# A mixture of experts whose token rows are gathered by one-hot matrix products instead of through DRAM

## The edit

In the second mixture, y is no longer stored to DRAM and no rows are fetched from there. VectorE builds, for each tile, a one-hot matrix (hot) from the distance between each token's slot and each position (far), and TensorE makes the transposed tile directly as eight accumulated products of y (stationary) and hot, one for each 128 tokens. Gate and up come through the ring of the first mixture, padded from 352 to 384 columns, and are the stationary side, three products each; the turn of the hidden tile falls away. The tiles' experts are worked out ahead of the slots, and the table, which now only the scatter needs, is made in the first step of the loop. Some buffers move to other places in the shared region.

```diff
+F2_PAD = -(-F2 // P) * P
...
-            sp.dma_start(g2_sb[:, :, :], gate2).then_inc(sem("g2_in"), 16)
-            sp.dma_start(u2_sb[:, :, :], up2).then_inc(sem("u2_in"), 16)
...
+            def weights_in(k):
+                n, F = (TILES1, F1) if k == 0 else (TILES2, F2_PAD)
+                sp.wait_ge(sem("tile_expert"), k + 1)
+                for s in range(n):
...
+                    if k or s >= WR:
+                        sp.wait_ge(sem("up_ps"), TILES1 * k + max(s - WR + 1, 0))
+                    for ring, weights in ((g_ring, (gate1, gate2)[k]), (u_ring, (up1, up2)[k])):
+                        sp.dma_start(ring[:, s % WR, 0:F],
...
-            tokens_out(0)
-            weights_in()
+            tokens_out()
+            weights_in(0)
             results_in(0, TILES1)
-            tokens_out(1)
+            weights_in(1)
             results_in(1, TILES2)
...
# GpSimd
                 if k == 0:
-                    pool.wait_ge(sem("zeroed"), 32)
-                pool.wait_ge(sem(f"y_out{k}"), 16 * B * (2 - k))
-                pool.wait_ge(sem("row_from"), k + 1)
-                for s in range(XR):
-                    fetch(s)
+                    pool.wait_ge(sem("zeroed"), 16)
+                    pool.wait_ge(sem("y_out"), 32 * B)
+                    pool.wait_ge(sem("row_from"), 1)
+                    for s in range(XR):
+                        fetch(s)
...
-                    if s + XR < n:
+                    if k == 0 and s + XR < n:
                         fetch(s + XR)
...
# TensorE
                 def tile_T(s):
-                    pe.wait_ge(sem(f"xsl{s % XR}"), 16 * turns(k, s, XR))
                     if s >= 1:
                         pe.wait_ge(sem("xslT"), s + s0)
-                    pe.transpose(bank[0][:, 0:P], xsl[:, s % XR, :], ident).then_inc(sem("xT_ps"), 1)
+                    if k == 0:
+                        pe.wait_ge(sem(f"xsl{s % XR}"), 16 * (s // XR + 1))
+                        ins = pe.transpose(bank[0][:, 0:P], xsl[:, s % XR, :], ident)
+                    else:
+                        pe.wait_ge(sem("hot"), s + 1)
+                        for t in range(NT):
+                            ins = mm(bank[0][:, 0:P], y[:, t, :], hot[:, s % 2, t, :], start=t == 0, stop=t == NT - 1)
+                    ins.then_inc(sem("xT_ps"), 1)
...
-                    else:
-                        for j, (m, done) in enumerate(((g2_sb, "gate_ps"), (u2_sb, "up_ps"))):
-                            mm(bank[4 + 2 * odd + j][:, 0:F], xslT[:, odd, :],
-                               m[:, bass.ds(e, 1), :].rearrange("p a f -> p (a f)")).then_inc(sem(done), 1)
-
-                def turn(s, odd):
+                    before = -(-(TILES1 - s % WR) // WR) if k else 0
+                    pe.wait_ge(sem(f"weights{s % WR}"), 32 * (before + s // WR + 1))
+                    for j, (ring, done) in enumerate(((g_ring, "gate_ps"), (u_ring, "up_ps"))):
+                        for c in range(FC):
+                            ins = mm(bank[4 + 2 * odd + j][:, c * P:c * P + P],
+                                     ring[:, s % WR, c * P:c * P + P], xslT[:, odd, :])
+                        ins.then_inc(sem(done), 1)
...
                 def step(s, odd):
                     if s + 1 < n:
                         tile_T(s + 1)
...
+                    if k == 1 and s == 0:
+                        table()
+                    if s >= 1:
+                        down(s - 1, 1 - odd, experts[s - 1])
                     if s + 1 < n:
                         gate_up(s + 1, 1 - odd, experts[s + 1])
...
+                if k == 1:
+                    keep_warm(14, 6)
+                pe.wait_ge(sem("tile_expert"), k + 1)
...
# VectorE
+                if k == 1:
+                    tiles_experts()
...
+                def one_hot(s):
+                    if s >= 2:
+                        dve.wait_ge(sem("xT_ps"), s + (s0 - 1))
+                    dve.tensor_scalar(hot[:, s % 2, :, :], far[:, :, :], float(P * s), None, ALU.is_equal)\
+                        .then_inc(sem("hot"), 1)
+
+                if k == 1:
+                    link(tt(far[:, :, :], over(slotf[:, 0:NT], P), along(w("iota"), NT), ALU.subtract))
+                    one_hot(0)
+                    one_hot(1)
...
                     if s < n:
                         hidden(s, s % 2)
+                    if k == 1 and s == 0:
+                        dve.wait_ge(sem("table_ps"), 2)
+                        rows_to()
+                    if k == 1 and s + 2 < n:
+                        one_hot(s + 2)
+                    if s >= 1:
+                        result(s - 1)
```

More of the change, by code:

```diff
@@ L99, in row @@
             return rows[:, o:o + n]
-        g1_ring = sb("g1_ring", [P, WR, F1])
-        u1_ring = sb("u1_ring", [P, WR, F1])
+        g_ring = sb("g_ring", [P, WR, F1])
+        u_ring = sb("u_ring", [P, WR, F1])
         d1_sb = sb("d1_sb", [P, E1, 4, D])
-        g2_sb = sb("g2_sb", [P, E2, F2])
-        u2_sb = sb("u2_sb", [P, E2, F2])
         ident, ones = w("ident"), w("ones")
@@ L217, in build @@
         tile_expert = sb("tile_expert", [1, TILES1], mybir.dt.int32)
-        pile = region([P, E1, E1], restart=True)
+        at[0] = 7680
+        pile = region([P, E1, E1])
         place = region([P, NT, 8])
@@ L226, in build @@
         hh = region([P, 2, F1])
-        hT = region([P, 2, F1])
         xslT = region([P, 2, D])
@@ L230, in build @@
         ysl = region([P, YR, D])
-        assert at[0] <= 5 * NT * D
+        far = region([P, NT, P])
+        hot = region([P, 2, NT, P])
+        assert at[0] <= 7680
         got = arena[:, 0:2 * NT * D].rearrange("p (t j d) -> p t j d", j=2, t=NT)
@@ L312, in _, with tokens_out @@
             sp.dma_start(d1_sb[:, :, :, :], down1).then_inc(sem("d1_in"), 16)
-            sp.dma_start(g2_sb[:, :, :], gate2).then_inc(sem("g2_in"), 16)
-            sp.dma_start(u2_sb[:, :, :], up2).then_inc(sem("u2_in"), 16)
             sp.dma_start(d2_sb[:, :, :, :], down2).then_inc(sem("d2_in"), 16)
             sp.wait_ge(sem("zeros"), 1)
[L318 to L323, removed]
+            sp.dma_start(token_rows[0:1, :], zeros[:, :]).then_inc(sem("zeroed"), 16)
+            def tokens_out():
+                rows_of = token_rows[1:1 + 2 * TOKENS, :].rearrange("(t p j) d -> j p t d", j=2, p=P)
                 for b in range(B):
-                    sp.wait_ge(sem("y"), NT * (3 + 2 * k) + TPB * (b + 1))
-                    for j in range(J):
+                    sp.wait_ge(sem("y"), NT * 3 + TPB * (b + 1))
+                    for j in range(2):
                         sp.dma_start(rows_of[j, :, TPB * b:TPB * b + TPB, :], y[:, TPB * b:TPB * b + TPB, :])\
-                            .then_inc(sem(f"y_out{k}"), 16)
+                            .then_inc(sem("y_out"), 16)
             def results_in(k, n):
@@ L336, in results_in @@
                     sp.dma_start(got[:, t:t + 2, 0:J, :], rows_of[:, t:t + 2, :, :]).then_inc(sem(f"got{t // 2}"), 16)
-            def weights_in():
-                sp.wait_ge(sem("tile_expert"), 1)
-                for s in range(TILES1):
+            def weights_in(k):
+                n, F = (TILES1, F1) if k == 0 else (TILES2, F2_PAD)
+                sp.wait_ge(sem("tile_expert"), k + 1)
+                for s in range(n):
                     e = nc.values_load(tile_expert[0:1, s:s + 1], (mybir.EngineType.SP,), min_val=0, max_val=7,
                                        skip_runtime_bounds_check_because="a count from 1 to 8, less one")
[L343 to L346, removed]
+                    if k or s >= WR:
+                        sp.wait_ge(sem("up_ps"), TILES1 * k + max(s - WR + 1, 0))
+                    for ring, weights in ((g_ring, (gate1, gate2)[k]), (u_ring, (up1, up2)[k])):
+                        sp.dma_start(ring[:, s % WR, 0:F],
                                      weights[:, bass.ds(e, 1), :].rearrange("p a f -> p (a f)"))\
                             .then_inc(sem(f"weights{s % WR}"), 16)
-            tokens_out(0)
-            weights_in()
+            tokens_out()
+            weights_in(0)
             results_in(0, TILES1)
-            tokens_out(1)
+            weights_in(1)
             results_in(1, TILES2)
@@ L432, in fetch @@
                     if s >= XR:
-                        pool.wait_ge(sem("xT_ps"), TILES1 * k + s - XR + 1)
-                    pool.indirect_dma_start(xsl[:, s % XR, :], None, token_rows[k], row_of(row_from, s))\
+                        pool.wait_ge(sem("xT_ps"), s - XR + 1)
+                    pool.indirect_dma_start(xsl[:, s % XR, :], None, token_rows, row_of(row_from, s))\
                         .then_inc(sem(f"xsl{s % XR}"), 16)
                 if k == 0:
-                    pool.wait_ge(sem("zeroed"), 32)
-                pool.wait_ge(sem(f"y_out{k}"), 16 * B * (2 - k))
-                pool.wait_ge(sem("row_from"), k + 1)
-                for s in range(XR):
```

(88 more changed lines are left out.)

## What the kernel has to compute

```python
def _L2_ffn_ref(hidden_states, router_w, gate_w, up_w, down_w):
    S, B, H, I, E = (64, 2, 128, 352, 8)
    router_logits = jnp.einsum('sbh,eh->sbe', hidden_states, router_w)
    routing_indices = jnp.argmax(router_logits, axis=-1)
    out = jnp.zeros_like(hidden_states)
    for e in range(E):
        mask = (routing_indices == e)[..., None]
        xe = jnp.where(mask, hidden_states, 0.0)
        g = jnp.einsum('sbh,ih->sbi', xe, gate_w[e])
        u = jnp.einsum('sbh,ih->sbi', xe, up_w[e])
        ye = jnp.einsum('sbi,hi->sbh', jax.nn.silu(g) * u, down_w[e])
        out = out + jnp.where(mask, ye, 0.0)
    return out
...
x = x + jnp.tanh(g_ffn[2]) * _L2_ffn_ref(_layernorm(x, axis=-1), L2_ffn_router_w, L2_ffn_gate_w, L2_ffn_up_w, L2_ffn_down_w)
```

## Where the time went without the edit

| | before |
|---|---|
| time, median of 3 runs | 391.8 us |
| the profiled execution's own time / its span | 391.95 / 390.1 us |
| TensorE busy (matmul) | 323.3 us (83%) |
| VectorE busy | 237.9 us (61%) |
| ScalarE busy | 150.9 us (39%) |
| GpSimd busy | 158.1 us (41%) |
| mean granted TensorE clock | 0.894 of full speed |
| DMA | 31.69 MB |

### One profiled run, no edit

One profiled execution on the slowest core, in us unless ns is written; L12 is line 12 of the kernel. 1 busy time (PEld: TensorE's weight loads), 2 busy tenths in 40 slices (PEclk: granted clock), 3 DMA queues, 4 the chain that ended last, 5 costly groups with the idle time before them and its releaser, 6 DMA issues.

```text
span 390.1 us, 7290 instructions
## 1 busy us (share of the span) xinstructions
PE 323.3 (83%) x2531; PEld 260.5 (67%) x2531; DVE 237.9 (61%) x736; ACT 150.9 (39%) x343; POOL 158.1 (41%) x183
## 2 busy tenths in 40 slices
PE   4969489997786999999999899789799989982633
PEld 3544336876685899999995477669576679961213
DVE  4573756997576155553357999764233234679876
ACT  3514227877312223232411687712054430330361
POOL 3349331333302477767314233340537752434002
PEclk9997959999998899999999999758699999997556
DMA  7990000000121777777240000000021212000001
GB/s 264 428 386 2 0 0 2 1 3 3 44 66 54 243 226 233 232 239 222 96 124 2 0 2 2 2 29 29 27 24 53 54 37 69 0 2 1 0 0 54
DMA packets 17991, 31.69 MB, mean 81 GB/s; under 512 B 2402, under 2 KB 9572, under 8 KB 17316
## 3 DMA queue, kind: packets, MB, share of 16 engines
q1 hardware_dynamic: 15524, 26.24, 19.9%
q0 software_dynamic: 2432, 4.99, 4.9%
HBM read 26.63 MB, written 4.59 MB: 80 GB/s over the span
## 4 chain that ended last, share of the span: by engine, by line
PE 48%; DVE 29%; issue 10%; POOL 5%; DMA 4%; ACT 4%; DVEq 0%; POOLq 0%; ACTq 0%; SPq 0%
PE bank L501 41%; DVE arena L1283 6%; DVE mx L1392 5%; PE bank L524 3%; POOL result_rows L449 2%; DVE stats L1289 2%; POOL arena L434 2%; DMA arena<-token_rows,row_from 2%; DVE y L1306 2%; PE bank L695 1%; DVE hmx L1759 1%; DVE x L1413 1%; PE bank L824 1%; ACT arena L1116 1%; DMA pack_a_sb<-pack_a 1%
## 5 line engine op out<-in xcount | busy, mean ns | idle before, releaser
L501 PE MATMUL bank<-pack_a_sb 128*128 128x128 f32 x420 | 57.0, 294 | 7.5 <-DMA pack_a_sb<-pack_a 4.2
L501 PEld LDWEIGHTS bank<-pack_a_sb 128*128 128x128 f32 x420 | 54.1, 208 | 8.2 <-DMA pack_a_sb<-pack_a 4.2
L1283 DVE TENSOR_TENSOR arena<-arena,bank 128x512 f32<-128x512 f32 (+1 forms) x38 | 23.6, 620 | 55.8 <-PE bank L501 54.9
L434 POOL DMA_INDIRECT arena<-token_rows,row_from x38 | 37.1, 977 | 40.5 <-DVE row_from L1527 29.5
L413 POOL TENSOR_TENSOR arena<-arena 128x512 f16<-128x512 f32 (+1 forms) x32 | 28.6, 916 | 60.3 <-ACT arena L1131 60.3
L449 POOL DMA_INDIRECT result_rows<-arena,row_to x38 | 37.6, 990 | 33.8 <-DVE arena L1555 28.4
L501 PE MATMUL bank<-kblk,arena 128*128 128x385 f32 (+3 forms) x112 | 40.0, 494 | 1.4 <-ACT arena L1100 0.9
L1182 ACT ACTIVATE arena<-bank 128x512 f32<-128x512 f32 (+1 forms) x38 | 20.7, 545 | 47.9 <-PE bank L501 47.9
L501 PE MATMUL bank<-d_sb,arena 128*128 (+1 forms) x274 | 37.2, 276 | 1.8 <-DVE arena L1555 1.8
L1033 ACT ACTIVATE yT<-bank 128x512 f32<-128x512 f32 x16 | 9.6, 598 | 67.8 <-PE bank L524 67.8
L501 PEld LDWEIGHTS bank<-d_sb,arena 128*128 128x128 f32 (+1 forms) x274 | 33.6, 192 | 2.7 <-issue 2.7
(11 more groups left out here) (267 smaller groups left out, 602.0 us busy)
## 6 DMA issues: line engine op xcount, KB each, us to landing
g_ring<-gate SPq DMA_DIRECT2D x23, 256.0 KB
u_ring<-up SPq DMA_DIRECT2D x23, 256.0 KB
d_sb<-down SPq DMA_DIRECT2D x1, 2048.0 KB, 14.5
d_sb<-down SPq DMA_DIRECT2D x1, 1536.0 KB, 23.0
token_rows<-y SPq DMA_DIRECT2D x6, 256.0 KB, 2.2
g_sb<-gate SPq DMA_DIRECT2D x1, 1408.0 KB, 17.1
u_sb<-up SPq DMA_DIRECT2D x1, 1408.0 KB, 19.8
pack_d_sb<-pack_d SPq DMA_DIRECT2D x1, 1175.0 KB, 9.2
```

What stands on the lines that cost most here:

```text
L434: pool.indirect_dma_start(xsl[:, s % XR, :], None, token_rows[k], row_of(row_from, s))\
L501: return pe.matmul(o, lhsT=l, rhs=r, start=start, stop=stop, skip_group_check=True)
L1283: return dve.tensor_tensor(o, a, b, op)
```

## Forecast, written ahead of the run

TensorE, at 3.80 us per tile of the second mixture, was to replace GpSimd as the bound. Loop 15.4 us longer, start 1.7 shorter, tail unchanged, perhaps a microsecond for the clock: about +14 us, 405.5 us, range 400 to 411.

## Timing with the edit

The kernel now needs 3.2% more time.

The changed kernel takes 406.99 us (median of 4 runs, 406.24 to 407.23) against 392.66 us before (390.86 to 394.83, 4 runs). The recorded ratio is 1.0322 with a 95% interval of 1.0277 to 1.0367; the two medians alone give 1.0365. It is slower by 13 to 14 us.

What follows compares the result with a forecast made beforehand.

Steps and rivals of the forecast that it cites:

- The main cause: Second mixture's tile loop: eight added float32 products per tile put TensorE at 3.80 us, above GpSimd's and VectorE's remaining work.
- The period, 17 products of 0.223 us = 3.80 us: Each tile of the second mixture needs 8 + 6 + 3 products on TensorE; period rises from 2.58 to 3.80 us.
- The loop, 56 us: Second mixture, first gate to last down product: 1.3 + 14 x 3.80 + some 1.5 us, 15.4 more than 40.65.
- The sum: Whole kernel: all terms together add about 14 us, giving 405.5 us.
- the two terms that the change was said to have: Second mixture: the tile loop 15.4 us longer, the way to its first gate product 1.7 us shorter.
- The start, 1.7 us less: Ahead of the second mixture's loop: first gate product at about 278 us against 279.79, 1.7 us less.
- A lower clock at the loop's start, perhaps a microsecond more: Start of the second mixture's loop: a lower clock may add a microsecond.
- The tail stays: Behind the second mixture's last tile: the time stays unchanged.
- What lies ahead of the rank totals: Everything before the token counts of each expert are ready: the prediction gave it no change in time.
- GpSimd bounds the kernel: Second mixture's loop before the change: GpSimd's scatters, each followed by a gather, start 2.58 us apart and set the limit.
- The way to the other side, one instruction for each gathering product: Loop's gathering products run as one instruction each: tile 2.9 us, kernel about 393 us; no separate chance given.

## Review

### Why the prediction was right

The forecast was 405.5 us (400 to 411), slower; 406.99 us was measured.

**The main cause.** The forecast was that TensorE's products for the gather would make it the limit of the loop, and so it came. Gathering a tile's rows by eight float32 products of y and a one-hot matrix costs TensorE 1.79 us for each tile, so that a tile takes 3.80 us there, where scatters in the middle of the loop before started every 2.58 us. The loop of fifteen tiles, from the first gate product to the last down product, grew from 40.65 to 55.97 us, with TensorE busy for 55.21 of them. With the gather alone put back to the indirect DMA the kernel took 390.8 us; with gate and up alone put back to the chip it still took 410.6 us; with four of the eight products 393.66 us; with all eight in float16 387.1 us; the kernel before took 393.43 us beside these. Each moves with TensorE's work on the gather. The last two build the one-hot matrices on VectorE as the changed kernel does, so that part of the change is not the cause.

**The period, 17 products of 0.223 us = 3.80 us.** Right: 3.80 us in the trace. The price came from the first mixture, where twelve such products filled 2.68 us.

**The loop, 56 us.** Right: 55.97 us.

**The sum.** In the traces the two terms that the change was said to have come to 15.32 - 2.42 = 12.9 us, where the forecast had 15.4 - 1.7 = 13.7. The two traced executions lie 15.3 us apart; the other 2.4 us stand ahead of the rank totals and behind the last tile, where the forecast put nothing. That the time came within 1.5 us of the forecast is in part luck: it owes something to this, and to the spread of the kernel before, whose median was 391.8 us in three runs, 392.66 with a fourth, and 393.43 beside the experiments.

**The start, 1.7 us less.** The direction held, and the term was too small: from the rank totals (the number of tokens of each expert) to the first gate the kernel before took 9.21 us and the changed one 6.79 us, 2.42 us less. The prediction took both VectorE passes over 1024 elements ahead of the first gather at 1.22 us. Building the distances (far) took that, but the two first one-hot matrices together took 1.29 us, about 0.65 us each.

**A lower clock at the loop's start, perhaps a microsecond more.** It didn't come. Between 274 us and the first gate the granted clock was 0.74 before and 1.00 after; in the loop it was 0.95 before and 1.00 after. So from 274 us to the end of the loop the changed kernel had full speed, which is the level of 2.4 GHz. TensorE ran fillers and gathering products there almost without a gap, 4.25 of 4.67 us up to the first gate; before, it was busy for 3.52 of 5.79 us, and the longest gap, 1.52 us, is put down in the trace to a wait for VectorE's list of the tiles' experts (tile_expert), which the change works out earlier.

**The tail stays.** It came out 1.1 us longer: from the last down product to the first use of the results read back it was 6.03 us before and 7.15 us after. In the four kernels of the experiments, which keep one half of the change or all of it with a cheaper gather, the same stretch took 5.94 to 6.08 us, so the traces do not put that microsecond down to the change.

**What lies ahead of the rank totals** was put at nothing, and came out 1.3 us longer: they were ready at 271.88 us instead of 270.58. Whether that belongs to the change is open. The four kernels of the experiments reach them at 271.81 to 274.40 us, all later than the one execution of the kernel before that was traced. A later landing of x, which sets the changed kernel back by 1.2 us at its first transposed tokens, does not explain it alone: with the gather put back that step came at the same time as before (9.54 against 9.56 us), and the totals at 271.86 us all the same.

**GpSimd bounds the kernel.** The forecast took GpSimd's alternating scatters and gathers, with 2.58 us from scatter to scatter, as the limit of the loop before. The traces bear that out for the middle of the loop only, though the sum doesn't hang on it. With the gather alone put back and the rest of the change kept, GpSimd again needed 23.11 us from the first scatter to the tenth, as before (23.16), and yet the loop took 36.74 us instead of 40.65 and the kernel 0.9921 of the time before (0.9892 to 0.9949). The 3.9 us came off the two ends: from the first gate product to the first scatter it was 7.00 us instead of 9.27, and from the tenth scatter to the last down product 6.63 instead of 8.22. At the ends TensorE's work counted: it was busy for 6.63 of those 7.00 us and for 8.69 of the 9.27, and a tile needs 2.12 us there with stationary gate and up, against about 2.3 before (two products of 0.6 us, 0.67 for down, and four transposes of 0.11). The clock does not tell the two apart: over the first of these stretches 0.78 was granted, and 0.79 before.

**The way to the other side, one instruction for each gathering product.** The forecast's strongest rival was that each product would run as one instruction of 0.112 us, a tile in 2.9 us and the kernel in about 393 us. It didn't hold for float32: the eight products stand as 16 instructions. With the gather in float16, one instruction each, the product falls from 0.224 to 0.056 us, a half of what the rival assumed, and the kernel takes 387.1 us, 1.8% less than the one before. The Trainium skill's page "FP8 and Floating Point Precision", section "TensorE Precision Notes", says that true float32 goes through the array in four passes. The trace agrees in time: 0.224 us is four times 0.056, though it shows two instructions and not four. The Trainium skill's page "TensorE: Matmul & The Clock Gate", section "Back-to-back issue gap", gives about 56 ns for 128 columns by its formula for an isolated product, and about 81 ns as measured in a sustained stream of weight loads and products. The float16 gather, eight such products in a row with their loads, took 0.45 us, 56 ns each: the trace fits the first figure and differs from the second.

### What to carry to other kernels

A gather by one-hot products moves work from a queue into TensorE, and its price can be read beforehand: the number of products for each tile times the time of one in the same element type, taken from a full stretch of the same trace. Compare that sum with the period that is there, engine by engine, ahead of the saving: here GpSimd had 1.3 us for each tile to give and TensorE was asked for 1.8. Whether such a gather pays was here a question of the element type, since float16 did the same eight products in a quarter of the time, at the price of rounding the rows.

When a change has two halves, run each half alone: here one half was worth about 3 us and the other cost some 17 (410.6 against 393.43 us).

### What the runs showed of the hardware beyond that

- A float32 product of 128x128 takes 0.224 us in two instructions, a float16 one 0.056 us in one, each instruction with a weight load of its own, all at the full granted clock. So one float32 instruction is as long as two float16 products. A float32 transpose (one instruction) takes about 0.11 us.
- Comparing 128x1024 float32 elements with a constant took VectorE 0.68 to 0.75 us (two in a row 1.29 us), whether it wrote float32 or float16; a subtraction of two tensors over as many elements took 1.22 us.
- Streaming 384 KB of weights for each tile cost almost nothing beside TensorE's work: with tiles of 2.12 us the ring kept TensorE waiting for 1.0 us in the whole loop, and with tiles of 3.80 us for none that the trace shows.
